# Router rows of ten token pairs read back in blocks and turned on VectorE; first expert's weights begun four units later; no closing GpSimd drain

### What is the reference?

```python
# x (3327, 512), adj (3327, 3327); all float32
A = adj + eye
d = rsqrt(A.sum(1))
x = x + elu((A * d[:, None] * d[None, :]) @ layernorm(x) @ w)
xf = layernorm(x)                                   # the router's and the experts' input
logits = relu(xf @ gw1 + gb1) @ gw2 + gb2           # (3327, 256) -> (3327, 8)
top_w, top_idx = top_k(softmax(logits), 2); top_w = softmax(top_w)
for e in range(8):                                  # 512 -> 1024 -> 512
    x = x + combine[:, e:e+1] * (gelu(xf @ we1[e] + be1[e]) @ we2[e] + be2[e])
```

### What does the change do?

For the ten pairs 0 to 9 (`TURNED` = 10) TensorE's transposes go. GpSimd stores the normalised rows earlier, then reads each tile back in four pieces of 32 partitions, each with 512-byte runs, into `x_p`, and VectorE turns the 32 x 32 blocks into the router's bank. Feature `p*4 + c` now lies on partition p, so `gw1` is loaded by `(p c)`, and the transposes that stay take every fourth column. The stages of these pairs are stretched by two units. The buffer `x_p` lies over that of the gathered rows, so the first gathers wait for the last turn. The first expert's first weights are begun 2 x RING instead of RING units behind the wait, and the block is closed without a GpSimd drain.

```diff
+        x_p = over("x_p", [P, 2, D], F32, nt_at)
...
+        TURNED = KNOWN[0]
...
+        STAGE_TURNED = {**STAGE, "turn0": 6, "xt0": 7, "turn1": 7, "xt1": 8, "gate": 9, "logit": 11, "rank": 13}
...
-            return pair_at[p] + int(STAGE[name] * spread[p])
+            return pair_at[p] + int((STAGE_TURNED if p < TURNED else STAGE)[name] * spread[p])
...
-        block = ctx.enter_context(nc.Block())
+        block = ctx.enter_context(nc.Block(no_gpsimd_drain=True))
...
-            sp.dma_start(gw1_raw[:, :, :], gw1.rearrange("(c p) n -> p c n", p=P)).then_inc(gw1_ld, 16)
+            sp.dma_start(gw1_raw[:, :, :], gw1.rearrange("(p c) n -> p c n", p=P)).then_inc(gw1_ld, 16)
...
-            w1_from = last_unit(NCH - 2) + 1 + w1_tile + RING
+            w1_from = last_unit(NCH - 2) + 1 + w1_tile + 2 * RING
...
+            def load_turned(p, q):
+                t = 2 * p + q
+                pool.wait_ge(xln_st[q], 16 * (p + 1))
+                if p > 0:
+                    pool.wait_ge(xt_ready, t - 1)
+                for b in range(PLANES):
+                    pool.dma_start(x_p[b * PP:(b + 1) * PP, q, :].rearrange("y (g w) -> y g w", g=PLANES),
+                                   xln[t * P:(t + 1) * P, b * PW:(b + 1) * PW]
+                                   .rearrange("(g y) w -> y g w", y=PP)).then_inc(xp_ld[q], 16)
...
+                pool.wait_ge(xt_ready, 2 * TURNED)
...
-                work.append((stage_at(p, "xt0") + REACT - 1, 3, store_rows, (p, 0)))
-                work.append((stage_at(p, "xt1") + REACT - 1, 3, store_rows, (p, 1)))
+                if p < TURNED:
+                    work.append((stage_at(p, "norm0") + REACT, 3, store_rows, (p, 0)))
+                    work.append((stage_at(p, "norm1") + REACT, 3, store_rows, (p, 1)))
+                    for q in range(2):
+                        work.append((stage_at(p, "norm1") + REACT + 1, 3, load_turned, (p, q)))
...
+            def turn_x(p, q):
+                t = 2 * p + q
+                dve.wait_ge(xp_ld[q], 16 * PLANES * (p + 1))
...
+                dve.transpose(bank[BG][:, :].rearrange("p (c g y) -> p g c y", c=DC, g=PLANES),
+                              x_p[:, q, :].rearrange("p (g x c) -> p g c x", g=PLANES, c=DC)).then_inc(xt_ready, 1)
...
             def transpose_x(p, q):
                 t = 2 * p + q
+                if p < TURNED:
+                    return
...
-                    last = pe.transpose(bank[router_bank(p)][:, d * P:(d + 1) * P], x_n[:, q, d * P:(d + 1) * P],
-                                        ident[:, :])
+                    last = pe.transpose(bank[router_bank(p)][:, d * P:(d + 1) * P], x_n[:, q, d:D:DC], ident[:, :])
```

More of the change, by code:

```diff
@@ L340, in build @@
         xln_st = [sem(f"xln_st{i}") for i in range(2)]
+        xp_ld = [sem(f"xp_ld{i}") for i in range(2)]
         xt_ready = sem("xt_ready")
@@ L450, in events @@
                 for name, fn in stages:
+                    if name not in STAGE and p >= TURNED:
+                        continue
                     found.setdefault(stage_at(p, name) + shift, []).append((fn, p))
@@ L793, in _ @@
                 work.append((stage_at(p, "norm1") + REACT, 2, norm2, (p, 1)))
-                work.append((stage_at(p, "xt0") + REACT - 1, 3, store_rows, (p, 0)))
-                work.append((stage_at(p, "xt1") + REACT - 1, 3, store_rows, (p, 1)))
+                if p < TURNED:
[3 more added lines that the diff above has]
+                        work.append((stage_at(p, "norm1") + REACT + 1, 3, load_turned, (p, q)))
+                else:
+                    work.append((stage_at(p, "xt0") + REACT - 1, 3, store_rows, (p, 0)))
+                    work.append((stage_at(p, "xt1") + REACT - 1, 3, store_rows, (p, 1)))
                 work.append((stage_at(p, "rank") + REACT, 4, scatter_lists, (p,)))
@@ L1140, in norm @@
                                   ALU.subtract, ALU.mult).then_inc(xl_done, 1)
+            def turn_x(p, q):
+                t = 2 * p + q
+                dve.wait_ge(xp_ld[q], 16 * PLANES * (p + 1))
+                if t == 0:
+                    dve.wait_ge(nt_lo_done, NT)
+                else:
+                    dve.wait_ge(xt_lo_done, t)
+                if p > 0:
+                    dve.wait_ge(g_done, GC * p)
+                dve.transpose(bank[BG][:, :].rearrange("p (c g y) -> p g c y", c=DC, g=PLANES),
+                              x_p[:, q, :].rearrange("p (g x c) -> p g c x", g=PLANES, c=DC)).then_inc(xt_ready, 1)
             def xt_rest(p, q):
@@ L1223, in _ @@
                            ("norm0", lambda p: norm(p, 0)), ("norm1", lambda p: norm(p, 1)),
-                           ("xt0", lambda p: xt_rest(p, 0)), ("xt1", lambda p: xt_rest(p, 1)),
+                           ("turn0", lambda p: turn_x(p, 0)), ("xt0", lambda p: xt_rest(p, 0)),
+                           ("turn1", lambda p: turn_x(p, 1)), ("xt1", lambda p: xt_rest(p, 1)),
                            ("logit", experts), ("rank", slots)], REACT)
@@ L1528, in transpose_x @@
                 t = 2 * p + q
+                if p < TURNED:
+                    return
                 pe.wait_ge(xl_done, t + 1)
-                if t == 0:
-                    pe.wait_ge(nt_lo_done, NT)
-                elif t == 2 * LAST:
+                if t == 2 * LAST:
                     pe.wait_ge(bank_read, NT)
@@ L1535, in transpose_x @@
                     pe.wait_ge(xt_lo_done, t)
-                if p > 0:
-                    pe.wait_ge(g_done, GC * p)
+                pe.wait_ge(g_done, GC * p)
                 for d in range(DC):
-                    last = pe.transpose(bank[router_bank(p)][:, d * P:(d + 1) * P], x_n[:, q, d * P:(d + 1) * P],
-                                        ident[:, :])
+                    last = pe.transpose(bank[router_bank(p)][:, d * P:(d + 1) * P], x_n[:, q, d:D:DC], ident[:, :])
                 last.then_inc(xt_ready, 1)
```

### Where does the old version spend its time?

How to read it: one execution, slowest core, us unless ns; L and a number is a source line. 1 busy time by engine, 2 the same in 40 slices (tenths; PEclk the granted TensorE clock), 3 DMA queues, 4 the chain that set the end, 5 groups by cost and what they waited for, 6 DMA issues and landing times.

```text
span 1315.8 us, 22016 instructions
## 1 busy us (share of the span) xinstructions
PE 1283.5 (98%) x7301; PEld 1108.7 (84%) x7301; DVE 877.1 (67%) x1582; ACT 729.1 (55%) x1166; POOL 536.6 (41%) x599
## 2 busy tenths in 40 slices
PE   6999999999999999999999999999999999999995
PEld 5888888888888888878898998898889889888894
DVE  6555455554455544566776887888879788787873
ACT  6888842322333233233663675777667676675772
POOL 3333232211222211224434553746648275473741
PEclk9999999999999999999999999999999999999998
DMA  9999955444545444457725868376753786662331
GB/s 344 392 390 377 334 194 143 116 109 135 125 126 138 104 124 132 116 144 220 212 40 153 270 171 251 79 202 177 226 154 62 228 269 182 207 181 48 64 59 24
DMA packets 142485, 230.96 MB, mean 176 GB/s; under 512 B 35488, under 2 KB 74144, under 8 KB 142416
## 3 DMA queue, kind: packets, MB, share of 16 engines
q1 hardware_dynamic: 118560, 175.49, 43.3%
q0 software_dynamic: 23856, 54.59, 17.0%
HBM read 257.78 MB, written 30.96 MB: 219 GB/s over the span
## 4 chain that ended last, share of the span: by engine, by line
PE 82%; DVE 4%; issue 1%; ACT 1%; POOL 0%; DVEq 0%; ACTq 0%; POOLq 0%
PE bank L1502 27%; PE bank L1503 26%; PE bank L1504 26%; PE bank L1539 1%; PE bank L1560 1%; PE bank L1623 1%; PE bank L1651 1%; DVE w_lo L1269 0%; DVE h_lo L1313 0%; ACT bank L996 0%; ACT w_hi L969 0%; DVE hot L1172 0%; POOL out_rows L813 0%; DVE a_lo L1105 0%; DVE stat L1130 0%
## 5 line engine op out<-in xcount | busy, mean ns | idle before, releaser
L1502 PE MATMUL bank<-zs,a_hi 128*128 128x512 f32 x676 | 268.8, 398 | 0.8 <-DVE a_lo L1105 0.7
L1504 PE MATMUL bank<-zs,a_lo 128*128 128x512 f32 x676 | 264.6, 391 | 0.0
L1503 PE MATMUL bank<-zs,a_hi 128*128 128x512 f32 x676 | 263.7, 390 | 0.0
L1502 PE MATMUL bank<-xe_hi,w_hi 128*128 128x256 f32 x832 | 232.5, 279 | 1.0 <-DVE xe_lo L1282 0.6
L1503 PE MATMUL bank<-xe_lo,w_hi 128*128 128x256 f32 x832 | 229.9, 276 | 0.0
L1504 PE MATMUL bank<-xe_hi,w_lo 128*128 128x256 f32 x832 | 229.9, 276 | 0.0
L726 POOL DMA_INDIRECT x_g<-xln,row_x x148 | 188.1, 1271 | 57.0 <-issue 32.9
L1105 DVE TENSOR_TENSOR a_lo<-a_raw,a_hi 128x512 fp32r<-128x512 f32 (+1 forms) x182 | 116.9, 648 | 123.4 <-ACT a_hi L944 122.4
L944 ACT ACTIVATE a_hi<-a_raw 128x512 fp32r<-128x512 f32 (+1 forms) x182 | 108.4, 597 | 151.3 <-PE bank L1504 137.6
L979 ACT ACTIVATE w_hi<-w_raw 128x1024 fp32r<-128x1024 f32 x124 | 129.7, 1063 | 105.7 <-PE bank L1504 101.3
L1502 PE MATMUL bank<-w_hi,h_hi 128*128 128x512 f32 x472 | 185.4, 393 | 1.6 <-DVE h_lo L1313 1.6
(11 more groups left out here) (224 smaller groups left out, 2228.1 us busy)
## 6 DMA issues: line engine op xcount, KB each, us to landing
w_raw<-we_in SPq DMA_DIRECT2D x248, 512.0 KB
row_in<-adj_in SPq DMA_DIRECT2D x52, 832.0 KB, 7.0
a_raw<-adj_t_in SPq DMA_DIRECT2D x156, 256.0 KB, 3.1
x_in<-x_in SPq DMA_DIRECT2D x52, 256.0 KB, 5.3
be_sb<-be_in POOLq DMA_DIRECT2D x31, 256.0 KB, 5.8
out_rows<-x_in POOLq DMA_DIRECT2D x26, 256.0 KB, 3.8
xln<-x_n POOLq DMA_DIRECT2D x26, 256.0 KB, 4.7
a_raw<-adj_t_in SPq DMA_DIRECT2D x26, 128.0 KB, 3.7
```

Of the source, the lines that this page charges most:

```text
L1502: pe.matmul(dst, a_h, b_h, start=start, stop=False)
L1503: pe.matmul(dst, a_h, b_l, start=False, stop=False)
L1504: return pe.matmul(dst, a_l, b_h, start=False, stop=stop)
```

### What were the times without the change?

| | before |
|---|---|
| median of 3 runs | 1315.49 us (1315.48 to 1317.36) |
| the profiled execution, own time | 1317.37 us |
| the profiled execution, span | 1315.8 us |
| TensorE busy | 1283.5 us (98%) |
| VectorE busy | 877.1 us (67%) |
| ScalarE busy | 729.1 us (55%) |
| GpSimd busy | 536.6 us (41%) |
| mean granted TensorE clock | 0.995 |
| moved by DMA | 230.96 MB |

### What happened to the run time?

Slower: a run takes 1.2% more time than it did.

| | before | after |
|---|---|---|
| median | 1315.66 us (4 runs) | 1331.41 us (1329.59 to 1333.18, 4 runs) |
| ratio, 95% interval | | 1.0119 [1.0106, 1.0132] |
| span of the profiled execution | 1315.8 us | 1328.7 us |
| TensorE busy | 1283.5 us | 1282.2 us |
| VectorE, GpSimd busy | 877.1, 536.6 us | 895.6, 574.8 us |

The account below looks back on a forecast made before the run. TensorE was taken as the bound, busy all 120 us from 300 to 420 us. 1315.5 - 8.8 (transposes) - 2 (weights) - 1 (drain) = 1303.7, plus 1.3 for small new waits, giving 1305 us, range 1299 to 1312.

Parts of the forecast that it names:

- some 4 us to spare before the gate: Read-back chain: turn about 11 us behind the second normalisation; after turn, ScalarE's copy and remainder, some 4 us left before the gate.
- For small new waits I add 1.3: Whole kernel: an allowance of 1.3 us for small new waits, taking the sum from 1303.7 to 1305 us.
- The input ring runs several units ahead: At the gate: the read-back chain's margin is close, but inputs are prepared several units ahead; no size of its own.
- Transposes off TensorE, 8.8 us: Router's tiles: four transposes of each of 20 tiles go, 0.35 + 0.09 = 0.44 us a tile, 8.8 us won.
- VectorE has room for 20 turns: VectorE: 20 turns of 1.09 us, 22 us in some 400 us, fall into idle time.
- Weights four units later, 2 us: Near 585 us, TensorE idle 2.36 us: starting expert weights four units later puts row loads ahead of them, 2 us won.
- The drain, 1 us "with no row to price it": Kernel end: leaving out the closing drain was put at 1 us won, with no profile row to price it.
- The strongest way to the other side: Read-back behind list scatters holds VectorE beyond the ring's slack; TensorE starves 1.5 us a pair net; 1319 us; slower: chance 0.08.

### Why was the prediction wrong?

It said 1305 us (1299 to 1312) and faster; the kernel took 1331.4. The main cause: the router's rows of ten pairs now go through memory and back before VectorE turns them, and in every second pair this ends after TensorE has reached the gate, the first matmuls that use them. In pair 1 the way from the end of the first normalisation to the last remainder takes 16.7 us (8.8 before), and the gate comes after 12.6. Over five such pairs TensorE stood still for 20.6 us. Around these waits it ran 20.5 us at half clock; 2.6 us of that lay inside the waits, and the 17.9 us in which it worked cost half, about 9.0 us. With the list scatters put behind the next pair's read-back, and the turns, the gate and all behind it two units later, both almost vanished and the turning kernel took 1304.9 us.

- **Step that failed: "some 4 us to spare before the gate".** The prediction put the turn "about 11 us" behind the second normalisation, and that nearly held: the second tile's turn began 9.3 to 12.3 us behind it. With the turn, ScalarE's copy and the remainder, 2.4 us more, 4 us to spare would need the gate some 17.5 us behind it. The gate came after 14.3 us in pairs 0, 2, 4, 6 and 8, which left 0.6 to 2.5 us, and after only 9.3 to 10.5 us in pairs 1, 3, 5, 7 and 9, for which TensorE waited 3.6 to 4.7 us. In the kernel before it was 10.3 to 11.2 us in all ten: the stretch by two units bought nearly 4 us in one half of the pairs and nothing in the other, because there the previous pair's routing moved directly ahead of the normalisation on VectorE, and its four list scatters ahead of it on GpSimd. Moving the scatters alone took the waits from 20.6 to 8.6 us and the kernel to 1312.8 us; the two units more took the rest.
- **"For small new waits I add 1.3".** The new waits with the clock behind them cost about 31 us: 20.6 + 9.0, and 1.5 for one input remainder in pair 7.
- **"The input ring runs several units ahead" does not help.** The ring covers VectorE's delay in preparing inputs; the gate stands in TensorE's own order, and everything behind it waits with it.
- **Transposes off TensorE, 8.8 us: right in kind.** With the scatters moved and two units more for the chain the turning kernel took 1304.9 us, the kernel with only the later weights and without the drain 1308.1, so 3.2 us less. Adding what the first lost to its own waits (2.63 us for an input remainder, 1.7 us of half clock behind it, 0.8 us at the gate) gives 8.3.
- **VectorE has room for 20 turns: right.** A turn took 1.10 us, and VectorE's busy time rose by 18.5 us (877.1 to 895.6) over the kernel. What the turns waited for was the read-back.
- **Weights four units later, 2 us: right in kind, a little small.** The kernel with only the later weights and without the drain was 8.2 us faster by the medians, of which the end made 5.4, so the weights won about 2.8. The 2.36 us of idle time was gone, and so was the half clock behind it (1.7 us lost), which the prediction had left out.
- **The drain, 1 us "with no row to price it": there was a row.** The closing line's instructions hold a GpSimd DRAIN of 5.38 us in the trace before; without it the end after the last matmul is 5.4 to 5.5 us shorter.
- **The strongest way to the other side** named the right place (scatters ahead of the next pair's normalisation), but another path: it had VectorE held so long that TensorE lacks inputs, and that cost one wait of 1.5 us; the rest was at the gate. It also gave this way little chance, and its 1319 us is too low by its own words: ten pairs at 1.5 us net, less 2 and 1, would be 1327.5. Measured, it was about 4.1 us in every second pair plus the clock: 20.6 + 9.0 + 1.5 - 8.8 = 22.3 us lost. Between the changed kernel and the one with the later weights and without the drain alone, 22.1 us were measured in the profiled executions (1328.7 and 1306.6 us) and 23.3 between the medians.

The Trainium skill, page "DMA: Bandwidth & Descriptors", section "Anatomy of one DMA — SWDGE (gpsimd) path", gives a fixed cost of about 2 us and bytes over 436 GB/s for a transfer that GpSimd issues, most of the fixed part being the confirmation that the last byte has landed. By that, as an estimate from the page, a 256 KB store takes 2.6 us and a 64 KB read-back 2.15. The shortest landings in the changed kernel's trace agree (2.5 and 2.1 us), its medians do not (4.7 and 3.3 us), beside the adjacency loads and other stores; the medians are what a plan has to hold. The page "VectorE: DVE Perf Modes", section "The three transpose paths", says that VectorE turns 32 x 32 blocks only; this trace agrees in that each tile needed four block loads before its turn of 1.10 us.

### What carries over to other kernels?

Work taken off the bounding engine is only won if its replacement is ready when that engine reaches the use. Write down both times from one common event, for the worst of the repeated cases and not the mean one: here five of ten pairs had 4 us less room than the others, because the pair ahead of them was two units closer.

When stages are stretched, look at what now stands directly ahead of the next group's first step in every in-order queue. And price each idle gap of TensorE with the clock behind it: here 20.6 us of waits cost about 30.

### What did the runs show of the hardware?

- With all five waits of 3.57 us and more, TensorE's granted clock fell to half (1.2 GHz) for 3.4 us or, once, 6.8; with the 4.73 us wait it fell 2.2 us before the wait ended, with the others near its end or up to 1.2 us behind it. It also fell for 3.4 us behind those of 2.36 us (kernel before), 2.37 (scatters moved), 2.10 and 2.36 (scatters moved, turns and gate one unit later) and 2.63 us (two units later). At the other waits of 1.36 to 1.87 us it stayed at 2.4 GHz. Length alone doesn't tell: a wait of 2.48 us, in the kernel with one unit more, left the clock full.
- The closing GpSimd drain took 5.38 us in a kernel with hundreds of GpSimd transfers; nothing in the kernel waited for it but the end.
- In pair 1, read-backs issued 1.1 us behind the second store took 6.6 us to the first turn, those issued 4.1 us behind it 5.0, so an earlier issue gave back only half of its lead.
- TensorE's transposes whose data columns are taken at a stride of four took 0.38 to 0.50 us for a group of four to the next matmul (six groups, 603 to 662 us, changed kernel), against 0.35 to 0.38 with adjacent columns (groups at full clock from 582 to 644 us, kernel before).
